# Query, key and value products of the chosen tokens: from f32 to three f32r products of split operands

## The edit

The three weights of the chosen tokens now lie in one tile, which is split into high and low parts in eight pieces, one in each of the local tiles 2 to 9 of the last batch: ScalarE copies a piece to f32r, GpSimd subtracts. The transposed rows are split likewise, ScalarE making the high part and VectorE the low part. Every product of queries, keys and values becomes three f32r products. The output weight moves to another place in memory.

```diff
+        def chosen_weights(n):
+            at = slice(CC * 3 * IN // WCHUNKS * n, CC * 3 * IN // WCHUNKS * (n + 1))
+            return flat(k["hW"][:])[:, at], flat(hWhi[:])[:, at], flat(k["hWlo"][:])[:, at]
...
@@ gpsimd, local tiles
                         for g in (2 * t - 2, 2 * t - 1):
                             gather(g)
                         pool.wait_ge(x_gathered, 32 * t)
+                    if gathers and 2 <= t < 2 + WCHUNKS:
+                        w, hi, lo = chosen_weights(t - 2)
+                        pool.wait_ge(hWhi_made, t - 1)
+                        pool.tensor_tensor(lo, w, hi.bitcast(F32), ALU.subtract).then_inc(hWlo_made, 1)
...
@@ scalar, local tiles
                     if t < TB:
                         weigh(t, 1)
+                    if last and 2 <= t < 2 + WCHUNKS:
+                        if t == 2:
+                            act.wait_ge(hw_loaded, 16 * 3)
+                        w, hi, _ = chosen_weights(t - 2)
+                        act.activation(hi, w, ACT.Copy).then_inc(hWhi_made, 1)
...
-        def scale_turned(dve, n):
-            gam = k["gam"]
-            if n == 0:
-                dve.wait_ge(k["null_loaded"], 16 * (H + 2))
-            for c in range(CC):
-                dve.wait_ge(x_turned, 2 * n + c + 1)
-                dve.tensor_scalar(xT[:, c], ps[4 + c][:, 0:3 * P], gam[:, c:c + 1], None, ALU.mult).then_inc(xT_made, 1)
+        def high_turned(act, n):
+            if n == 0:
+                act.wait_ge(k["null_loaded"], 16 * (H + 2))
+            for c in range(CC):
+                act.wait_ge(x_turned, 2 * n + c + 1)
+                act.activation(xThi[:, c], ps[4 + c][:, 0:3 * P], ACT.Copy, scale=k["gam"][:, c:c + 1]).then_inc(xhi_made, 1)
+
+        def low_turned(dve, n):
+            for c in range(CC):
+                dve.wait_ge(xhi_made, 2 * n + c + 1)
+                dve.scalar_tensor_tensor(xTlo[:, c], ps[4 + c][:, 0:3 * P], k["gam"][:, c:c + 1], xThi[:, c].bitcast(F32),
+                                         ALU.mult, ALU.subtract).then_inc(xT_made, 1)
+
+        def passes():
+            Whi, Wlo = k["hWhi"], k["hWlo"]
+            return [(w, xx, c) for w, xx in ((Whi, xThi), (Wlo, xThi), (Whi, xTlo)) for c in range(CC)]
...
@@ scalar, chosen stage
             queries_keys(0)
+            high_turned(act, 1)
             weigh(0)
...
                 else:
                     weigh(b + 1)
                 if b + 2 < B:
+                    high_turned(act, b + 2)
                     queries_keys(b + 2)
...
@@ tensor, chosen stage
                 for m in range(HP):
-                    for c in range(CC):
-                        ins = pe.matmul(ps[6][:, P * m:P * (m + 1)], Wq[:, c, P * m:P * (m + 1)], xT[:, c, 0:P],
-                                        start=(c == 0), stop=(c == CC - 1))
+                    for q, (w, xx, c) in enumerate(passes()):
+                        ins = pe.matmul(ps[6][:, P * m:P * (m + 1)], w[:, c, P * m:P * (m + 1)], xx[:, c, 0:P],
+                                        start=(q == 0), stop=(q == 3 * CC - 1))
                 ins.then_inc(q_mult, 1)
...
-            pe.wait_ge(k["hw_loaded"], 16 * 3)
+            pe.wait_ge(k["hWlo_made"], WCHUNKS)
```

More of the change, by code:

```diff
@@ L99, in __init__ @@
         self.k, self.ps, self.s = k, ps, s
+        with ExitStack() as early:
+            k["hWo"] = Space(s.nc, early, "chosen").sb("Wo", [P, HP, C])
         self.y, self.yT = s.sb("y", [P, 2, C]), s.sb("yT", [P, 2, CC, P])
@@ L773, in windowed_attention @@
         projected, z_made, out_made = s.sem("w_projected"), s.sem("z_made"), s.sem("out_made")
+        hWhi = s.sb("hWhi", [P, CC, 3 * IN], F32R)
+        hWhi_made, hWlo_made = s.sem("hWhi_made"), s.sem("hWlo_made")
+        k["hWhi"], k["hWhi_made"], k["hWlo_made"] = hWhi, hWhi_made, hWlo_made
+        def chosen_weights(n):
+            at = slice(CC * 3 * IN // WCHUNKS * n, CC * 3 * IN // WCHUNKS * (n + 1))
+            return flat(k["hW"][:])[:, at], flat(hWhi[:])[:, at], flat(k["hWlo"][:])[:, at]
         k["scale_step"], k["zeroed"], k["null_loaded"], k["hw_loaded"] = scale_step, zeroed, null_loaded, hw_loaded
@@ L819, in sync @@
             sp.wait_ge(qkv_mult, NG * B)
-            sp.dma_start(k["hWq"][:], d["hWqT"].rearrange("(k p) n -> p k n", p=P)).then_inc(hw_loaded, 16)
-            sp.dma_start(k["hWkv"][:], d["hWkvT"].rearrange("(k p) n -> p k n", p=P)).then_inc(hw_loaded, 16)
+            sp.dma_start(k["hW"][:, :, 0:IN], d["hWqT"].rearrange("(k p) n -> p k n", p=P)).then_inc(hw_loaded, 16)
+            sp.dma_start(k["hW"][:, :, IN:3 * IN], d["hWkvT"].rearrange("(k p) n -> p k n", p=P)).then_inc(hw_loaded, 16)
+            sp.wait_ge(ylo_made, NT)
             sp.dma_start(k["hWo"][:], d["hWoutT"].rearrange("(k p) n -> p k n", p=P)).then_inc(hw_loaded, 16)
@@ L948, in batch_row @@
                     renew(b * 2 + 3)
+                if last:
+                    chosen["high_turned"](act, 0)
             batch_row(0, "descend", first=True)
@@ L1164, in batch_row @@
                     if t == TB + 2 and last:
-                        chosen["scale_turned"](dve, 0)
+                        chosen["low_turned"](dve, 0)
                     ahead = t == TB + 1 and not last
@@ L1458, in chosen_attention @@
     ident, tg, IDX, X, mv, scl = k["ident"], k["tg"], k["IDX"], k["X"], k["xmv"], k["scl"]
-    Wq, Wkv, Wo = k["hWq"], k["hWkv"], k["hWo"]
     with ExitStack() as stack:
         s = Space(nc, stack, "chosen", sems)
-        s.sb("weights", [P, 3 * CC * IN + HP * C])
+        s.sb("weights", [P, 6 * CC * IN])
         Z, out_rows = s.sb("Z", [P, B, C]), s.sb("out_rows", [P, B, C])
-        xn, xT = s.sb("xn", [P, 2, 3, C]), s.sb("xT", [P, CC, 3 * P])
+        xn = s.sb("xn", [P, 2, 3, C])
+        xThi, xTlo = s.sb("xThi", [P, CC, 3 * P], F32R), s.sb("xTlo", [P, CC, 3 * P], F32R)
         QT, KT, V = s.sb("QT", [P, HP, P]), s.sb("KT", [P, HP, NKV]), s.sb("V", [P, 2, 2, IN])
@@ L1483, in chosen_attention @@
             "centred", "xn_first", "xn_made", "x_turned", "xT_made"))
+        xhi_made = s.sem("xhi_made")
         q_mult, k_mult, v_mult = s.sem("q_mult"), s.sem("k_mult"), s.sem("v_mult")
@@ L1636, in vector @@
             values(0)
-            scale_turned(dve, 1)
+            low_turned(dve, 1)
             maxima(0)
@@ L1649, in vector @@
                 if b + 2 < B:
-                    scale_turned(dve, b + 2)
+                    low_turned(dve, b + 2)
                 dve.wait_ge(projected, b + 1)
@@ L1660, in tensor @@
         def tensor(pe):
-            NK, NV = k["NK"], k["NV"]
+            NK, NV, Wo = k["NK"], k["NV"], k["hWo"]
             def queries_keys(n):
@@ L1665, in queries_keys @@
                 for m in range(HP):
-                    for c in range(CC):
-                        ins = pe.matmul(ps[6][:, P * m:P * (m + 1)], Wq[:, c, P * m:P * (m + 1)], xT[:, c, 0:P],
-                                        start=(c == 0), stop=(c == CC - 1))
+                    for q, (w, xx, c) in enumerate(passes()):
+                        ins = pe.matmul(ps[6][:, P * m:P * (m + 1)], w[:, c, P * m:P * (m + 1)], xx[:, c, 0:P],
+                                        start=(q == 0), stop=(q == 3 * CC - 1))
                 ins.then_inc(q_mult, 1)
                 for m in range(HP):
-                    for c in range(CC):
-                        ins = pe.matmul(ps[4 + m // 2][:, NKV * (m % 2):NKV * (m % 2 + 1)], Wkv[:, c, P * m:P * (m + 1)],
-                                        xT[:, c, P:3 * P], start=(c == 0), stop=(c == CC - 1))
+                    for q, (w, xx, c) in enumerate(passes()):
+                        ins = pe.matmul(ps[4 + m // 2][:, NKV * (m % 2):NKV * (m % 2 + 1)], w[:, c, IN + P * m:IN + P * (m + 1)],
+                                        xx[:, c, P:3 * P], start=(q == 0), stop=(q == 3 * CC - 1))
                     if m % 2:
@@ L1681, in values @@
                         pe.wait_ge(kt_made, 2 * n + 1)
-                    for c in range(CC):
-                        ins = pe.matmul(v_banks[j], xT[:, c, P * (j + 1):P * (j + 2)], Wkv[:, c, IN:2 * IN],
-                                        start=(c == 0), stop=(c == CC - 1))
+                    for q, (w, xx, c) in enumerate(passes()):
+                        ins = pe.matmul(v_banks[j], xx[:, c, P * (j + 1):P * (j + 2)], w[:, c, 2 * IN:3 * IN],
+                                        start=(q == 0), stop=(q == 3 * CC - 1))
                     ins.then_inc(v_mult, 1)
@@ L1766, in tensor @@
                     values(b + 2)
-        return {"engines": (gpsimd, scalar, vector, tensor), "first_rows": first_rows, "scale_turned": scale_turned, "turn": turn}
+        return {"engines": (gpsimd, scalar, vector, tensor), "first_rows": first_rows, "high_turned": high_turned, "low_turned": low_turned, "turn": turn}
 def build_program(nc, d):
@@ L1791, in build_program @@
                 w = Space(nc, early, "chosen")
```

(2 more changed lines are left out.)

## What the kernel has to compute

```python
def heavy_attn(xq, ctx, scores_kv, gamma, Wq, Wkv, Wout, null_kv):   # b=4, 128 queries, 256 keys, D=256
    xq = _rms(xq, gamma)
    ctx = _rms(ctx, gamma)
    q = (xq @ Wq.T).reshape(b, -1, H, DH).transpose(0, 2, 1, 3)      # H=8, DH=64
    kv = (ctx @ Wkv.T).reshape(b, -1, H, 2 * DH).transpose(0, 2, 1, 3)
    k, v = (kv[..., :DH], kv[..., DH:])
    ...
    sim = jnp.einsum('bhid,bhjd->bhij', q, k) * SCALE
    attn = jax.nn.softmax(sim, axis=-1)
    o = jnp.einsum('bhij,bhjd->bhid', attn, v)
    return o.transpose(0, 2, 1, 3).reshape(b, -1, H * DH) @ Wout.T
...
light = local_attn(_ln(x, ln_w, ln_b), Wqkv, Wout_l)
sq, iq = route(x, rt_q, NQ)                                          # NQ=128
skv, ikv = route(x, rt_kv, NKV)                                      # NKV=256
xq, xkv = x[br, iq], x[br, ikv]
heavy = heavy_attn(xq, xkv, skv, gamma, Wq, Wkv, Wout_h, null_kv) * sq[..., None]
out = jnp.broadcast_to(null_q[None, None, :], (b, n, d)).at[br, iq].set(heavy)
return out + light
```

## Baseline

| what | value |
|---|---|
| median of three runs (lowest, highest) | 870.42 us (866.15, 872.3) |
| profiled execution, and its span | 867.44 us, 865.7 us |
| PE busy / DVE / ACT / POOL | 818.6 / 529.9 / 519.2 / 255.7 us |
| granted TensorE clock, mean | 0.995 of full speed |
| chain that ended last, by engine | PE 72%, DVE 11%, ACT 6%, issue 5%, POOL 3% |
| line 685 in that chain (f32r, 256 columns, 960 products) | 13% of the span |
| line 1293 (local projections, f32r, 512 columns) | 14% of the span |
| line 1683 (values of the chosen tokens, f32) | 2% of the span |

### Profiler output for the unedited kernel

The page is one execution under the profiler, slowest core; times in us unless marked ns, Lnnn a source line. Parts: engine busy times, 40 slices in busy tenths (PEclk is TensorE's granted clock), DMA queues, the critical chain, the costliest instruction groups (busy, mean ns, idle before and its releaser), DMA issues.

```text
span 865.7 us, 20108 instructions
## 1 busy us (share of the span) xinstructions
PE 818.6 (95%) x7374; PEld 710.9 (82%) x7374; DVE 529.9 (61%) x1506; ACT 519.2 (60%) x2088; POOL 255.7 (30%) x217
## 2 busy tenths in 40 slices
PE   8999988999899899899999999999889999998995
PEld 6789977998899799878888888878778778886774
DVE  2567876666677577853655346554786745645553
ACT  2678657875787698456765566645655357623332
POOL 1142413331342254202441124301433026654000
PEclk9999999999999999999999999999999999999999
DMA  9710000100011001110011001100001003220000
GB/s 261 242 43 30 34 26 13 36 29 22 12 37 36 14 25 37 41 35 2 20 39 43 1 2 33 44 25 2 10 30 50 13 2 135 69 68 25 8 7 12
DMA packets 31686, 34.92 MB, mean 40 GB/s; under 512 B 4144, under 2 KB 29808, under 8 KB 31600
## 3 DMA queue, kind: packets, MB, share of 16 engines
q1 hardware_dynamic: 29920, 30.80, 10.9%
q0 software_dynamic: 960, 2.62, 1.0%
q10 hardware_dynamic: 720, 0.39, 0.2%
HBM read 16.50 MB, written 13.11 MB: 34 GB/s over the span
## 4 chain that ended last, share of the span: by engine, by line
PE 72%; DVE 11%; ACT 6%; issue 5%; POOL 3%; DMA 2%; DVEq 0%; SPq 0%; POOLq 0%
PE psum L1293 14%; PE psum L685 13%; PE psum L649 9%; PE psum L1407 5%; PE psum L630 3%; PE psum L1428 3%; PE psum L1438 3%; PE psum L1327 3%; ACT cross_probs L402 2%; PE psum L581 2%; PE psum L665 2%; PE psum L1384 2%; PE psum L1683 2%; PE psum L597 2%; POOL window_E L851 1%
## 5 line engine op out<-in xcount | busy, mean ns | idle before, releaser
L402 ACT ACTIVATE cross_probs<-psum,cross_mx 128x77 f32<-128x77 f32 x512 | 159.3, 364 | 55.8 <-DVE cross_mx L490 55.7
L851 POOL TENSOR_TENSOR window_E<-window_E,window_wrc 128x768 f32<-128x768 f32 x64 | 93.3, 1472 | 233.8 <-DVE window_wrc L1206 226.7
L322 POOL TENSOR_TENSOR cross_probs<-cross_probs,cross_rc 128x1232 f32<-128x1232 f32 x32 | 72.4, 2261 | 218.1 <-DVE cross_rc L558 218.1
L402 ACT ACTIVATION_READ_ACCUMULATOR cross_probs<-psum,cross_mx 128x1 f32 x512 | 125.1, 246 | 0.0
L899 ACT ACTIVATE window_E<-psum,window_wmx 128x192 f32<-128x192 f32 x256 | 103.7, 435 | 28.9 <-DVE window_wmx L1155 28.6
L685 PE MATMUL psum<-cross_Uhi,cross_pThi 128*128 128x256 f32 x320 | 93.1, 291 | 5.4 <-DVE cross_pTlo L498 5.4
L685 PE MATMUL psum<-cross_Uhi,cross_pTlo 128*128 128x256 f32 x320 | 90.5, 283 | 0.0
L685 PE MATMUL psum<-cross_Ulo,cross_pThi 128*128 128x256 f32 x320 | 90.4, 283 | 0.0
L685 PEld LDWEIGHTS psum<-cross_Uhi,cross_pThi 128*128 128x128 f32 x320 | 61.1, 191 | 7.2 <-issue 4.8
L1155 DVE TENSOR_REDUCE window_wmx<-psum 128x4 f32<-128x768 f32 x64 | 58.2, 950 | 8.7 <-PE psum L1334 8.5
L1407 PE MATMUL psum<-window_WoT,window_OT 128*128 128x256 f32 x256 | 62.0, 385 | 1.0 <-ACT window_OT L940 1.0
(11 more groups left out here) (249 smaller groups left out, 1956.7 us busy)
## 6 DMA issues: line engine op xcount, KB each, us to landing
all_XR<-x SPq DMA_DIRECT2D x4, 1024.0 KB, 13.0
x_rows<-cross_x1b SPq DMA_DIRECT2D x32, 128.0 KB, 1.7
all_XR<-cross_x1b SPq DMA_DIRECT2D x32, 128.0 KB, 2.0
z_rows<-all_XR SPq DMA_DIRECT2D x32, 128.0 KB, 1.7
out<-window_outb SPq DMA_DIRECT2D x32, 128.0 KB, 1.7
window_Wst<-WqkvT SPq DMA_DIRECT2D x1, 1536.0 KB, 6.2
cross_WqT<-xWqT SPq DMA_DIRECT2D x1, 1024.0 KB, 14.1
cross_Wo<-xWo SPq DMA_DIRECT2D x1, 1024.0 KB, 15.0
```

The costliest lines, as they stand in the source:

```text
L322: pool.tensor_tensor(pr, pr, cols(rc[:, t % 2], M), ALU.mult).then_inc(probs_made, 1)
L402: ins = act.activation(probs[:, t % 4, at], banks_s[j][:, M * hd - c0:M * (hd + 1) - c0], ACT.Exp, bias=mx[:, t % 2, hd:hd + 1], accum_out ...
L851: pool.tensor_tensor(e, e, cols(rc[:, t % 2, 4 * g:4 * g + 4], 3 * W), ALU.mult).then_inc(probs_made, 1)
```

## Expected

GpSimd was taken to pace the last local batch, then TensorE the chosen stage. Subtractions +4.1, products -0.8 and ScalarE's wait +1.4 summed to +4.7, or 875 us; doubt about queries made it 877, range 868 to 886.

## Timing with the edit

New time over old: 1.0138, so slower.

| | before | after |
|---|---|---|
| median (lowest to highest) | 870.31 us (866.15 to 872.3, 4 runs) | 879.94 us (877.84 to 882.59, 4 runs) |
| ratio, 95% interval | | 1.0138 [1.0105, 1.017] |
| profiled execution, its span | 867.44, 865.7 us | 882.59, 880.8 us |
| granted clock, mean, of the profiled execution | 0.995 | 0.983 |

The kernel became 1.4% slower. The profiled execution after is the slowest of its four, so 15.1 us of span must not be read as the size of the loss: 1.5 us of it was there before the last local batch began, and 2.3 us of it come from TensorE operations that ran at the lower clock near the end (granted 0.50 from 866 to 870 us).

What follows compares the result with a forecast made beforehand.

Steps and rivals of the forecast that it cites:

- GpSimd as the pace of the last local batch: Last local batch: GpSimd's 7.98 us tile sets the pace; four subtractions before the last pair of gathers add +4.1 us.
- That the wait would hide them: GpSimd's last local tiles: the subtractions hide in the gathers' wait; with queries costing columns alone, 867 us.
- the way to no loss: Whole kernel at 867 us, not slower: queries cost columns alone (24 x 0.06) and subtractions hide in the gathers' wait.
- The products: TensorE's chosen batches: values and keys save about 0.45 and 0.65 us, queries lose 0.9; four batches gain 0.8.
- The strongest way to more: Chosen queries: 128-column products no faster than f32, 24 x 0.22 = 5.3 us, +3.5 a batch, 884 us in all.
- ScalarE in the path: Last two chosen batches: high half waits for ScalarE's exponentials, low half lands some 0.7 us late, +1.4 us.
- the 1.4 for ScalarE: The sum's term for the last two chosen batches, whose low half lands some 0.7 us after queries would start.
- the 2 us of lean for the queries: Chosen queries: doubt about their cost at 128 columns moved the forecast from the summed 875 to 877 us.

## Afterwards

### Why the prediction was right on the time and wrong on its parts

**The main cause.** The kernel went from 870.31 to 879.94 us. GpSimd's eight subtractions, put into the last local tiles to make the low parts of the weights, are the whole loss, as far as the runs resolve it. With them left out and all else of the change kept, the kernel took 866.91 us against 867.46 before, a ratio of 0.9993 [0.996, 1.0027]; with them kept and the chosen tokens multiplied in f32 as before, the ratio was 1.0121 [1.0083, 1.0159]; the change itself has 1.0138.

**GpSimd as the pace of the last local batch: right, undersized.** The prediction put four subtractions of 1.01 us on the path to the last gather, +4.1 us. The path on GpSimd, from its first scaling in the last local batch that stands in the chain to the issue of the twelfth and last gather, grew from 49.55 to 55.81 us, +6.3, in the change; with five of the subtractions it took 55.77 us and with none 49.63. The four durations are in it as forecast. The rest, 2.4 us, is the wait for the gathered rows, which in two tiles was 2.96 and 2.97 us instead of 1.8 to 1.9; the prediction took that wait as unchanged. Such late rows came only in the three kernels that have the subtraction behind the wait. What delayed them is open; no run was made for it.

**That the wait would hide them: ruled out by where they stand.** The prediction named this as part of the way to no loss. Behind the wait the subtractions hide nothing. Put ahead of it, those on this path vanish: the tile took 7.95 us, that path 49.77 us, and the kernel 871.55 us, 1.0053 [1.003, 1.0076] of the time before instead of 1.0138. The 4.1 us that it still loses to the kernel before lie in the tail, told next.

**The step that was missing: the tail.** The prediction counted four of the eight subtractions and took the others as free. The other four fall on VectorE's twelve small operations on the variances, which the first chosen rows wait for: the fifth by moving GpSimd's next scaling later, onto the first of them, the last three by themselves. The first of the twelve before the change, and then the timeline of the changed kernel, both engines:

```profile
763.06 0.28 DVE L1227 TENSOR_SCALAR window_hA<-all_xmv 128x12 f32<-128x12 f32 x1
```

```profile
770.70 2.90 POOL L863 TENSOR_TENSOR window_E<-window_E,window_wrc 128x768 f32<-128x768 f32 x2
770.96 1.23 DVE L1250 TENSOR_SCALAR window_hA<-all_xmv 128x12 f32<-128x12 f32 x1
772.23 1.39 DVE L1252 TENSOR_TENSOR window_hA<-window_hA,all_xmv 128x12 f32<-128x12 f32 x1
773.55 1.00 POOL L871 TENSOR_TENSOR chosen_Wlo<-chosen_W,window_hWhi 128x384 fp32r<-128x384 f32 x1
773.65 0.93 DVE L84 TENSOR_SCALAR all_scl<-window_hA 128x12 int32<-128x12 int32 x1
774.51 0.73 POOL L877 TENSOR_TENSOR window_outb<-all_XR,local_null 128x256 f32<-128x256 f32 x1
774.61 0.65 DVE L87 TENSOR_TENSOR window_hB<-all_scl 128x12 f32<-128x12 f32 x1
775.30 0.17 DVE L89 SCALAR_TENSOR_TENSOR window_hB<-window_hB,window_hA 128x12 f32<-128x12 f32 x1
775.31 1.02 POOL L871 TENSOR_TENSOR chosen_Wlo<-chosen_W,window_hWhi 128x384 fp32r<-128x384 f32 x1
775.50 0.86 DVE L91 SCALAR_TENSOR_TENSOR all_scl<-window_hB,all_scl 128x12 f32<-128x12 f32 x1
```

One of these operations of 12 columns takes 0.17 us when it starts while GpSimd is between instructions and 0.65 to 0.93 when it starts during one; it then ends with GpSimd's instruction or within 0.1 us of its end (0.93 from 773.65 ends at 774.58, GpSimd's 1.00 from 773.55 at 774.55). The first took 1.23 us instead of 0.28 in the same way: it started 0.26 us into GpSimd's scaling, where before it had started 1.2 us into one. Not every small operation is held: a reciprocal of 4 columns with one input, at 763.85 in the changed kernel, took its usual 0.18 us inside GpSimd's scalings from 761.78 to 764.67. The chain on the variances grew from 4.61 to 7.76 us. It was 4.60 with no subtraction and 5.56 with the last three left out. The Trainium skill, "SBUF — State Buffer", section "SBUF: two separate sides", says that VectorE and GpSimd share a port pair that is "an **exclusive lock**, not a bandwidth split", held for the whole instruction by whichever starts first, GpSimd's or a VectorE instruction that runs in a two-port mode or has two inputs in SBUF. The ends of the held operations agree with it; which mode the one-input operations among them ran in, no trace here shows.

Behind that chain TensorE waits, and its clock falls. From VectorE's first operation on the chosen rows to the first query product it was 8.20 us instead of 5.84. TensorE's last local products and the chosen transposes took 6.10 us of it instead of 3.74, which is the whole difference. Stretches of the changed kernel (columns: time, PE, PEld, DVE, ACT and POOL busy, PEclk, DMA share, GB/s):

```profile
775.00:780.00 5.00, 2.49 (x23) 1.92 (x21) 4.69 (x13) 0.35 (x1) 2.96 (x4) 0.95 0.23 79
780.00:785.00 5.00, 4.10 (x27) 3.47 (x28) 1.66 (x4) 1.76 (x3) 0.73 (x1) 0.50 0.15 52
```

TensorE was busy for 2.49 of 5 us, and in the next 5 the granted clock was 0.50, which is the lower level, 1.2 GHz; six transposes of the chosen rows took 1.48 us there and 0.81 before. In the kernel before TensorE was busy for 4.06 us of the five in the same place (765 to 770), and the clock stayed at 1.00. Without the subtractions, or with five of them, VectorE's chain took 4.60 or 5.56 us, the clock stayed at 1.00 there and the stretch took 5.84 us. With the subtractions ahead of the wait the chain took 6.80 us and the stretch 7.15, with all eight behind it and f32 products 7.75 and 8.70; in both the granted clock fell, to 0.66 and 0.50 in a stretch of 5 us.

**The products: right that they bring almost nothing.** The prediction gave a batch 0.2 us, with values at 3.0, keys at 2.8 and queries at 2.7 us, from 3.45, 3.46 and 1.78. They measured 2.81, 2.88 and 2.90, a gain of 0.1. The queries lose 1.1 us of what keys and values save. The strongest way to more, queries at the f32 rate of 0.22 us a product and 884 us in all (its own terms, 2.6 us more in each of four batches, make 885), did not come about: the product took 0.12 us, as the key product of twice its columns did. With everything of the change but the subtractions the kernel took 866.91 us against 867.46, so neither the products' gain nor ScalarE's new step shows in the time.

**ScalarE in the path: right in kind, far too large.** The prediction added 0.7 us in each of two batches for the high half behind the exponentials. The high copy put 0.48 us into the chain and the low steps 0.50 and 0.62 us, but from the last step on the maxima (815.21) to the queries (820.96) it was 5.75 us against 5.54 (802.80 to 808.34): +0.2. VectorE's first low step (819.76) ran beside ScalarE's second copy, which ended at 820.2; the prediction does not show how it came to 0.7.

So the forecast of 877 us, range 868 to 886, held the measured 879.94, with only part of the mechanism: 6.3 us on the path to the last gather, 3.2 in VectorE's chain and 2.4 behind it came from the subtractions where 4.1 were counted, while the 1.4 for ScalarE, most of which did not occur, and the 2 us of lean for the queries filled part of the gap. That the total came out so near is in part luck. Its chances, 0.46 for slower by over 1% and 0.47 for within 1%, left open what came, slower by 1.4%. The three stretches are of two single executions and add up to 11.9 us, more than the 9.6 us between the medians, since the profiled execution after is the slowest of its four. Such stretches fit the other kernels: with five subtractions the stretches grew by 7.2 us and the median by 7.1, with the subtractions ahead of the wait by 3.7 and 4.1.

### What to carry to other kernels

Work for an engine with low total busy time (GpSimd 30%) is free only where that engine is not the pace; where it is, put the work ahead of a wait that the engine has anyway, not behind it. Where GpSimd and VectorE work side by side, small VectorE operations can last until the end of the GpSimd instruction that they meet (0.17 us became 0.65 to 0.93 here, though a reciprocal was not held), so late GpSimd work belongs away from a chain of them. And three products for one paid here at 256 and 512 columns and not at 128: at 128 columns three f32r products cost 1.6 times the one f32 product (2.90 against 1.78 us), at 256 they cost 0.83 of it (2.88 against 3.46) and at 512 0.81 (2.81 against 3.45).

### What the runs showed of the hardware that was not expected

- An f32r product with a 128x128 stationary operand took 0.11 to 0.12 us whether 128 or 256 columns were moved, and 0.23 us for 512 (2.81 / 12).
- The granted clock varied from one execution to the next of the same kernel, and the time with it: the kernel before ran 863.9 us at a mean clock of 0.999 and 873.7 at 0.984. Executions at 0.994 compare as 868.4 to 868.9 us before, 867.6 without subtractions, 873.4 with five and 875.6 with all eight and f32 products. In all four traces of kernels with f32r products for the chosen tokens the granted clock fell to between 0.50 and 0.76 for 5 us somewhere between 850 and 870 us, and their chosen stage took 92.6 to 95.6 us; in the two with f32 products it stayed at 1.00 until TensorE was done or nearly so, and the stage took 92.1. Six single executions do not show that the products cause it, and the medians show no cost of it (866.91 against 867.46 us without subtractions).
- The pairs of gathered rows landed later in some tiles when GpSimd's subtraction stood behind the wait (by 1.0 to 1.3 us in two tiles in two of the kernels, by 0.6 to 0.7 in three tiles in the third), and in none when it was absent or stood ahead.
